# Cross attention of a two-layer decoder: loops over batch rows replaced by one unrolled order of alternating own and context calls

## The diff under test

CrossPrep, which prepared the next batch row, and the loops of the stage go; a class Cross takes their place, with all four rows unrolled: 32 calls, own and context by turns. The order of every piece of work is made once, as a list of slots (three for each key tile of a call), and all engines walk through it. During call n come the maxima and the chain of call n + 2, the three rows of the queries of call n + 1, and the output of call n - 1. The projection of a finished row runs inside the second call of the next, the next row's preparation in its first, second, fourth and eighth call. Jobs share the same three banks in turn, each bank with its own semaphores. ScalarE evicts the turned input, projections and turned output (VectorE before); VectorE evicts the values straight into place (before, ScalarE copied them there); VectorE splits the first own half of the first row, GpSimd the rest; own and context parts have store semaphores of their own, and the first row's own keys are stored and loaded before its second half is made. GpSimd adds the projection's bias to x ahead of time. The arithmetic and the sizes of the matmuls stay as they were.

```diff
--- before
+++ after
-class CrossPrep:
...
-        calls = [(own, 0), (own, 1), (con, 0), (con, 1), (con, 2), (con, 3), (own, 2), (own, 3)]
-        counts = (0, 0, 5, 5, 5, prep.STEPS - 15, 0, 0)
-        prep_at = [range(sum(counts[:i]), sum(counts[:i + 1])) for i in range(len(calls))]
-        at = Attention(k, sb, sem, bank, calls, prep, prep_at)
-        pr = Project(nc, k, sb, sem, bank, "pr", prep.ln.xT)
...
+        xa = Cross(nc, k, sb, ps, sem)
...
+class Cross:
...
+    RING = 3
+    CALLS = 2 * NG
+    SCALE = HD ** -0.5
+    RINGED = ("turn", "project", "context", "own V", "con V", "max", "row", "out", "yt", "proj")
+    def kind(self, n):
+        return self.con if n % 2 else self.own
+    def group(self, n):
+        return n % self.CALLS // 2
+    def buffer(self, n):
+        return self.group(n) % 2
+    def plan(self):
+        self.uses, self.job = 0, {}
+        self.start = self.enter(
+            [Job("stats", 0), Job("rstd", 0), Job("scale", 0)] + [Job("turn", 0, h) for h in range(KD)]
+            + [Job("project", 0, 0, a) for a in range(3)] + [Job("first split")]
+            + [Job("context", 0, 0, a) for a in range(4)] + [Job("own V", 0, v) for v in range(TT // 2)]
+            + self.maxima(0) + [Job("chain", 0)] + self.half_of(0, 1) + self.rows(0))
+        self.places = []
+        for n in range(B * self.CALLS):
+            slots = [[] for _ in range(3 * len(self.kind(n).tiles))]
+            b, m = divmod(n, self.CALLS)
+            last = b == B - 1
+            beside = []
+            if n == 0:
+                beside += self.maxima(1) + [Job("chain", 1)]
+            if n + 2 < B * self.CALLS:
+                beside += self.maxima(n + 2) + [Job("chain", n + 2)]
+            if n == 0:
+                beside[-9:-9] = self.rows(1)
+            extra = []
+            if m == 0:
+                extra += [Job("con V", b, v) for v in range(-(-CT // 2))]
+                if not last:
+                    extra += [Job("stats", b + 1), Job("rstd", b + 1)]
+            if m == 1 and not last:
+                extra += [Job("scale", b + 1)] + [Job("turn", b + 1, h) for h in range(KD)] + self.half_of(b + 1, 0)
+            if m == 1 and b:
+                extra = [Job("yt", b - 1, h) for h in range(KD)] + [Job("proj", b - 1, v) for v in range(2)] + extra
+            if m == 3 and not last:
+                extra += self.half_of(b + 1, 1)
+            if m == 7 and not last:
+                extra += [Job("own V", b + 1, v) for v in range(TT // 2)]
+            for at, job in enumerate(extra):
+                beside.insert((at + 1) * (len(beside) - at) // (len(extra) + 1) + at, job)
+            first = 3
+            for at, job in enumerate(beside):
+                slots[first + at * (len(slots) - first) // len(beside)].append(job)
+            if n:
+                slots[3].insert(0, Job("out", n - 1))
+                if m == 0:
+                    slots[3].insert(1, Job("y", b - 1))
+            if n and n + 1 < B * self.CALLS:
+                for at, job in enumerate(self.rows(n + 1)):
+                    slots[4 + at // 2].append(job)
+            self.places.append([self.enter(s) for s in slots])
+        self.end = self.enter([Job("out", B * self.CALLS - 1), Job("y", B - 1)]
+                              + [Job("yt", B - 1, h) for h in range(KD)] + [Job("proj", B - 1, v) for v in range(2)])
+    def maxima(self, n):
+        return [Job("max", n, j) for j in range(self.kind(n).NM)]
+    def rows(self, n):
+        return [Job("row", n, h) for h in range(4)]
+    def half_of(self, b, half):
+        return [Job("project", b, half, a) for a in range(3)] + [Job("context", b, half, a) for a in range(4)]
+    def enter(self, jobs):
+        for job in jobs:
+            if job.what in self.RINGED:
+                job.bank, job.turn = self.uses % self.RING, self.uses // self.RING
+                self.uses += 1
+            self.job[(job.what,) + job.at] = job
+        return jobs
+    def ring(self, job):
+        return self.bank[:, 4 + job.bank, :]
...
+    def store_half(self, sp, b, half):
+        sp.wait_ge(self.s_split, self.split_done(b, half, 0))
+        self.store(sp, b, half, self.own)
+        sp.wait_ge(self.s_split, self.split_done(b, half, 1))
+        self.store(sp, b, half, self.con)
+    def load(self, sp, n):
+        kind, g, u, b = self.kind(n), self.group(n), self.buffer(n), n // self.CALLS
+        if n >= 4:
+            sp.wait_ge(self.scored, self.pairs[n - 3])
+        sp.wait_ge(self.stored[kind][g // 2], (b + 1) * Split.STORES * 16)
+        Split.load_queries(sp, kind.dq, b, g, kind.q[u], kind.loaded[u])
+        Split.load_keys(sp, kind.dk, b, g, kind.k[u], kind.loaded[u])
+    def load_context(self, sp, b):
+        if b:
+            last = self.job[("con V", b - 1, -(-CT // 2) - 1)]
+            sp.wait_ge(self.ring_full[last.bank], last.turn + 1)
+        sp.dma_start(self.cT[:], self.ctxT[b]).then_inc(self.s_cT, 16)
...
+        sp.wait_ge(self.s_first, 4)
+        self.store(sp, 0, 0, self.own)
+        self.load(sp, 0)
+        sp.wait_ge(self.s_split, self.split_done(0, 0, 1))
+        self.store(sp, 0, 0, self.con)
+        self.load(sp, 1)
+        self.load(sp, 2)
+        self.load(sp, 3)
+        self.store_half(sp, 0, 1)
+        for b in range(B):
+            n = b * self.CALLS
+            if b < B - 1:
+                self.load_context(sp, b + 1)
+            self.load(sp, n + 4)
+            self.load(sp, n + 5)
+            if b < B - 1:
+                self.store_half(sp, b + 1, 0)
+            self.load(sp, n + 6)
+            self.load(sp, n + 7)
+            if b < B - 1:
+                self.store_half(sp, b + 1, 1)
+                for m in range(8, 12):
+                    self.load(sp, n + m)
...
+    def tensor(self, pe):
+        pe.wait_ge(self.s_w, 64)
+        for job in self.start:
+            self.pe_job(pe, job)
+        pe.wait_ge(self.own.s_const, 4)
+        pe.wait_ge(self.con.s_const, 4)
+        for n, slots in enumerate(self.places):
+            for kt in range(len(slots) // 3):
+                self.pe_scores(pe, n, kt, 0)
+                for job in slots[3 * kt]:
+                    self.pe_job(pe, job)
+                self.pe_scores(pe, n, kt, 1)
+                for job in slots[3 * kt + 1]:
+                    self.pe_job(pe, job)
+                if kt:
+                    self.pe_values(pe, n, kt - 1)
+                elif n:
+                    self.pe_values(pe, n - 1, len(self.kind(n - 1).tiles) - 1)
+                for job in slots[3 * kt + 2]:
+                    self.pe_job(pe, job)
+        self.pe_values(pe, B * self.CALLS - 1, CT - 1)
+        for job in self.end:
+            self.pe_job(pe, job)
...
+    def act_job(self, act, job):
+        what = job.what
+        if what == "rstd":
+            self.ln.rstd_of(act, job.at[0])
+        elif what in ("turn", "project", "context", "row", "yt"):
+            src, free = self.ring(job), self.ring_free[job.bank]
+            if what == "project" or what == "context":
+                b, half, a = job.at
+                piece = what == "context"
+                if half == 0 and b:
+                    act.wait_ge(self.s_split, self.split_done(b - 1, 1, piece))
+                elif half == 1:
+                    if b == 0 and not piece:
+                        act.wait_ge(self.s_first, 4)
+                    else:
+                        act.wait_ge(self.s_split, self.split_done(b, 0, piece))
+            act.wait_ge(self.ring_full[job.bank], job.turn + 1)
+            if what == "turn":
+                act.activation(self.ln.xT[:, job.at[1], :], src, ACT.Copy).then_inc(free, 1)
+            elif what == "project":
+                act.activation(self.full[:, a * T:(a + 1) * T], src, ACT.Identity,
+                               bias=self.bcol[:, half, a:a + 1]).then_inc(free, 1)
+            elif what == "context":
+                at, N = self.con.chunks[a]
+                act.activation(self.full[:, 3 * T + at:3 * T + at + N], src[:, 0:N], ACT.Identity,
+                               bias=self.bcol[:, half, 3:4]).then_inc(free, 1)
+            elif what == "row":
+                n, h = job.at
+                act.activation(self.kind(n).q[self.buffer(n)][Heads.ROWS:Heads.FULL, h, :],
+                               src[Heads.ROWS:Heads.FULL, :], ACT.Copy).then_inc(free, 1)
+            else:
+                act.activation(self.prT[:, job.at[1], :], src, ACT.Copy).then_inc(free, 1)
+    def scalar(self, act):
+        act.preload_act_table_set(EXP_LN)
+        act.wait_ge(self.s_w, 64)
+        for job in self.start:
+            self.act_job(act, job)
+        for n, slots in enumerate(self.places):
+            for kt in range(len(slots) // 3):
+                self.act_weigh(act, n, kt, 0)
+                for job in slots[3 * kt]:
+                    self.act_job(act, job)
```

(92 more changed lines are left out.)

322 lines of the change are left out of this document (added).

## The computation

```python
# x: the layer norm of one batch row's tokens; 16 heads of 16 features
scale = np.float32(1.0 / np.sqrt(D))
q = _heads(x @ Wq + bq); k = _heads(x @ Wk + bk); v = _heads(x @ Wv + bv)
att = jnp.einsum('bhqd,bhkd->bhqk', q, k) * scale
att = jnp.where(causal[None, None], att, -jnp.inf)
y = jnp.einsum('bhqk,bhkd->bhqd', jax.nn.softmax(att, axis=-1), v)
qc = _heads(x @ Wcq + bcq); kc = _heads(cross_input @ Wck + bck); vc = _heads(cross_input @ Wcv + bcv)
attc = jnp.einsum('bhqd,bhkd->bhqk', qc, kc) * scale
y = y + jnp.einsum('bhqk,bhkd->bhqd', jax.nn.softmax(attc, axis=-1), vc)
return y @ Wp + bp
```

## The kernel as it stood

| | |
|---|---|
| median of 3 runs | 3546.73 us (3538.58 to 3547.42) |
| the profiled execution | 3543.75 us, span 3542.0 us |
| TensorE matmul busy in the span | 2867.7 us (81%) |
| VectorE busy | 1964.5 us (55%) |
| ScalarE busy | 1215.9 us (34%) |
| mean granted TensorE clock | 0.887 |
| the cross-attention stage, 2055 to 3378 us of the span | 1323 us; TensorE 1096.0, VectorE 796.3, ScalarE 595.1, GpSimd 203.9 us busy |

### One profiled run, no edit

The page is one execution under the profiler, slowest core; times in us unless marked ns, Lnnn a source line. Parts: engine busy times, 40 slices in busy tenths (PEclk is TensorE's granted clock), DMA queues, the critical chain, the costliest instruction groups (busy, mean ns, idle before and its releaser), DMA issues. The chain is left out here.

```text
span 3542.0 us, 44726 instructions
## 1 busy us (share of the span) xinstructions
PE 2867.7 (81%) x14956; PEld 1644.7 (46%) x14956; DVE 1964.5 (55%) x3786; ACT 1215.9 (34%) x1990; POOL 423.6 (12%) x234
## 2 busy tenths in 40 slices
PE   5888888988796699935877846987979798988968
PEld 4666666666465588822323222333323333332336
DVE  5667666666455111144666525754766576476575
ACT  2233233233132122202344501554345344635720
POOL 0000000000111311113233052112022011200000
PEclk8999999999797799966889976999789889988979
DMA  1000000000205555421221124214030421222000
GB/s 41 14 12 16 13 11 16 13 12 8 82 1 101 171 187 185 155 74 54 54 62 31 49 75 102 51 33 102 19 74 11 101 49 34 67 43 37 1 26 24
DMA packets 158545, 196.02 MB, mean 55 GB/s; under 512 B 21340, under 2 KB 138728, under 8 KB 158376
## 3 DMA queue, kind: packets, MB, share of 16 engines
q1 hardware_dynamic: 154632, 183.57, 19.8%
q0 software_dynamic: 3744, 10.26, 0.8%
HBM read 140.36 MB, written 53.43 MB: 55 GB/s over the span
## 5 line engine op out<-in xcount | busy, mean ns | idle before, releaser
L1810 DVE TENSOR_REDUCE xa_at_part<-xa_bank 128x1 f32<-128x400 f32 (+5 forms) x1280 | 624.2, 550 | 212.7 <-PE xa_bank L1665 114.7
L1903 ACT ACTIVATE xa_at_pr<-xa_bank 128x1024 f32<-128x1024 f32 (+3 forms) x544 | 495.4, 948 | 522.1 <-PE xa_bank L1696 329.1
L1665 PE MATMUL xa_bank<-xa_con_k,xa_con_q 96*128 96x400 bf16 (+1 forms) x1024 | 336.1, 380 | 68.6 <-DMA xa_con_k<-con_k_parts 48.4
L1665 PEld LDWEIGHTS xa_bank<-xa_con_k,xa_con_q 96*128 96x128 bf16 x1024 | 93.2, 101 | 379.2 <-DVE xa_at_part L1810 281.0
L1696 PE MATMUL xa_bank<-xa_con_q,xa_con_k 99*128 99x512 bf16 (+1 forms) x832 | 250.2, 391 | 5.1 <-ACT xa_at_pr L1903 3.9
L1718 PE MATMUL xa_bank<-xa_at_pr,xa_con_V 128*32 128x512 f32 (+1 forms) x1664 | 232.4, 625 | 0.0
L1810 DVE TENSOR_REDUCE sa_at_part<-sa_bank 128x1 f32<-128x512 f32 x256 | 158.7, 681 | 46.2 <-PE sa_bank L1665 46.1
L1471 ACT ACTIVATE ex_hT<-ex_bank,ex_b 128x256 f32<-128x256 f32 x184 | 77.1, 470 | 306.0 <-PE ex_bank L1313 306.0
L411 PE MATMUL ga_bank<-ga_X,ga_kTn 128*128 128x256 f32 x768 | 175.3, 381 | 0.0
L1903 ACT ACTIVATE sa_at_pr<-sa_bank 128x1024 f32<-128x1024 f32 x128 | 125.3, 1023 | 136.0 <-PE sa_bank L1696 135.6
L1313 PE MATMUL ex_bank<-ex_xgT,ex_W 128*128 128x256 f32 x736 | 165.3, 383 | 0.9 <-DVE ex_xgT L1411 0.9
(11 more groups left out here) (411 smaller groups left out, 4810.7 us busy)
## 6 DMA issues: line engine op xcount, KB each, us to landing
ex_W<-in_ex_w SPq DMA_DIRECT2D x46, 1024.0 KB, 5.4
con_k_parts<-xa_parts SPq DMA_DIRECT2D x24, 400.2 KB
xa_con_k<-con_k_parts SPq DMA_DIRECT2D x16, 600.4 KB, 10.0
ga_w<-in_ga_w SPq DMA_DIRECT2D x16, 448.0 KB
xa_con_k<-con_k_parts SPq DMA_DIRECT2D x16, 400.2 KB, 10.8
sa_q_parts<-sa_parts SPq DMA_DIRECT2D x48, 128.0 KB
sa_sa_q<-sa_q_parts SPq DMA_DIRECT2D x16, 384.0 KB, 3.9
own_q_parts<-xa_parts SPq DMA_DIRECT2D x48, 128.0 KB
```

What stands on the lines that cost most here:

```text
L1665: mm = pe.matmul(dst[:, 0:N], c.kind.q[c.u][0:Heads.ROWS, h, t * P:(t + 1) * P], c.kind.k[c.u][0:Heads.ROWS, h, at:at + N], start=True, st ...
L1810: dve.reduce_max(self.part[:, t, h, chunk:chunk + 1], self.bank[:, 4 + side % self.SIDES, 0:N], axis=AX).then_inc(self.side_free, 1)
L1903: act.activation(self.pr[0:kn, pair % self.PROBS, :, 0:hi - lo], self.bank[0:kn, r:r + 2, 0:hi - lo], ACT.Exp, scale=self.SCALE).then_inc( ...
```

## Timing with the edit

Change in run time: -6.0%.

The kernel takes 3330.45 us (median of 4 runs, 3325.06 to 3334.34) against 3545.97 us before: ratio 0.9395, 95% interval 0.9376 to 0.9414, so 215 us are gone. The profiled execution took 3334.34 us, with a span of 3332.6 us at a mean granted clock of 0.919. Everything outside cross attention is as long as before; the stage runs from 2055 to 3168 us, 1113 us instead of 1323. The first exponential starts at 2119 us instead of 2160.

A forecast was written before the change was run, and what follows sets the result against it. The prediction took cross attention to be bound by TensorE and the places where it stands still; 35 (opening) + 85 (idle time) + 55 (clock) = 175 us, from 3547 to about 3372, taken as 3378 us, range 3310 to 3455.

The forecast's parts named there:

- TensorE, and the places where it stands still, bound the stage: Cross-attention body: of 1218 us TensorE is busy 1056.7, with 161 us without a matmul and a mean granted clock of 0.88.
- The chain leaves the call boundary: Body: maxima two calls ahead remove TensorE's 32.7 us wait for the chain and, behind it, VectorE's 163.3 us for turned output.
- Context loads get an own call to hide in: Body: context key loads, with 48.4 us of waits, five of some 10 us, get an own call to hide in.
- The seam between batch rows becomes ordinary slots: Body, between batch rows: the seam, 18 us with 10 us of matmuls at one of them, becomes ordinary slots.
- The opening gives 35 us: Stage opening: storing and loading own keys at once saves some 35 of TensorE's 44 us wait; context keys still pass through DRAM.
- 85 us of idle time: Body: about 85 of the 161 us without a matmul come back.
- 55 us of clock: Body: granted clock at 0.93 instead of 0.88, worth about 55 us.
- It ends slower if each of 200 evictions on ScalarE holds TensorE for an exponential: ScalarE and shared banks: about 1 us for each of 200 evictions eats the gain, about 3572 us; slower had chance 0.05.

## Afterwards

### Why the prediction was right

**The main cause.** The gain comes from the order of the calls: own and context by turns, with maxima and chain two calls ahead. With the old order and maxima one call ahead, and the rest of the change in place but for the slots of the next row's preparation (unrolled, shared slots, evictions on ScalarE, short opening), the kernel took 3538.3 us, 0.9991 (0.998 to 1.0002) of the time before. From there the new order, with maxima two calls ahead but the chain still at the end of a call, took 3475.1 us, 63 us less, and the chain a call earlier, with maxima in the slots to the end of a call, gave the other 145 us to 3330.45. These steps are taken one after another in one sequence; in another sequence single parts may measure differently.

**TensorE, and the places where it stands still, bound the stage.** Right. The trace of the changed kernel has 80 us less idle time in the body (161.3 to 81.5) and 89 us less busy time (1056.7 to 967.5), with the granted clock at 0.97 instead of 0.88. VectorE's busy time (767 to 733 us) and ScalarE's (588 to 607) moved little.

**The chain leaves the call boundary.** Right, and the largest term. With the chain put back behind the last maximum the kernel took 3507.65 us, 177 more, with TensorE waiting 80.2 us for it in 30 waits. With the maxima ended earlier, so that the chain had room, it still took 3475.1 us, although that wait was down to 20.7 us: then the end of every call has no maxima left to feed TensorE and VectorE, which at one such end left VectorE idle for ten us. So a chain at the boundary was paid here either as a wait or as an empty stretch; that the empty stretch makes up the rest of the 145 us is read from the timeline and was not tried alone. With only the rows at the boundary the kernel took 27 us more. The prediction had named TensorE's 32.7 us of waits for the chain and the 163.3 us that VectorE waited for the output of a call, but not the empty stretch. Nor had it seen where the 32.7 us came from: in the kernel before, 21.6 of them are six waits behind chains that took 4.8 to 5.9 us beside GpSimd's splitting, as in

```profile
2741.16 3.25 POOL L2331 TENSOR_TENSOR xa_full<-xa_full,xa_parts 128x1601 f32<-128x1601 f32 x1
2741.36 3.09 DVE L1825 CAST xa_at_m<-xa_at_rest 128x16 bf16<-128x16 f32 x1
...
2744.73 1.54 PE L1678 MATMUL xa_bank<-c_identb,xa_at_m 128*3 128x128 bf16 x13 [2.86 <-DVE xa_at_m L1827]
```

No run moved the splitting away from the chain in the kernel before.

**Context loads get an own call to hide in.** Right: TensorE waits 2.3 us for context keys instead of 48.4, and with the old order in the unrolled kernel 58.6. This is part of the 63 us of the order.

**The seam between batch rows becomes ordinary slots.** Right, and small: with the projection of a finished row in one piece again the kernel took 21 us more.

**The opening gives 35 us.** Undersized: with only the opening put back (both halves of the heads stored before anything is loaded) the kernel took 3378.0 us, 47.5 more. I had kept a part of the 43.9 us wait for the context keys, but with the old opening in the changed kernel that wait was 57.6 us, against 20.3 with the new one.

**In the body, 85 us of idle time and 55 us of clock.** The 85 stand beside 80 in the trace. They were not worked out item by item, so the fit is in part luck: the waits for the chain and for context keys went down by 78.8 us, while TensorE now waits 19.9 us for the eviction of a call's output (3.1 before). The clock's 55 were the term that was mis-sized: 89 us of busy time went, as the clock rose to 0.97 and not to 0.93. The Trainium skill, TensorE: Matmul & The Clock Gate, section What's actually happening, has two rates of the array's clock, the lower one after idleness. The trace agrees on the two rates: two scores of 512 columns take 0.60 us in a filled stretch at a granted clock of 1.00, and 1.06 us at 0.50 at the emptied end of a call. The clock fell there behind two pauses of TensorE of 0.62 and 1.17 us, not behind one long standstill. But the terms of idle time and clock are not to be told apart by such a sum. With the chain at the end of a call and TensorE's waits for it filled with products that nobody reads, the clock rose from 0.85 to 0.93 and the time fell by 14 us only (3507.65 to 3493.95), nearer 45 if the some 30 us by which the filling outlasted the waits are taken off (an estimate). How much of the 215 us is the clock's own is not settled; that run suggests that closing the gaps matters more than keeping the clock up across them.

**It ends slower if each of 200 evictions on ScalarE holds TensorE for an exponential.** This did not happen. With the 72 evictions back on VectorE the kernel took 3333.62 us, ratio 0.9409 (0.9392 to 0.9427) against 0.9395 (0.9376 to 0.9414): no difference that can be measured. The other 128, copies of rows, were on ScalarE before the change too; in the body of the changed kernel no wait of TensorE's products for them is recorded.

**What stays open.** The unrolled kernel in the old order has a body of 1262 us, the kernel before one of 1218, which just eats the short opening. Some 17 of these 44 us are longer waits for context keys and products that stood in the opening before; the two differ in several more things (own values written at the seam, one list of slots for all engines), and none was tried alone. So the 63 us between the old order and the new may hold something of those too.

### What to carry to other kernels

When a call needs a short serial chain before it can start, try to prepare it two calls ahead, not one: one ahead, either TensorE waited for the chain at the boundary here (177 us slower), or the work that feeds it ended early and left an empty stretch (145 us slower). If buffers forbid two ahead, look at the order of calls first: with the two kinds by turns a buffer of context keys is wanted again four calls on instead of two, which also hid its loads here. Look too at what else runs beside the chain: GpSimd's long instructions stretched it from some 0.8 to 4.9 us (next section). A trace's split into idle time and time at a low clock is not a split of causes; the wait has to be taken away to see its price.

### What the runs showed of the hardware

A cast of 128x16 elements on VectorE, 0.18 us as a rule, took up to 3.1 us while GpSimd split keys. Two engines' rows from the timeline of the kernel with the chain put back at the end of a call:

```profile
2613.70 3.22 POOL L2936 TENSOR_TENSOR xa_full<-xa_full,xa_parts 128x1601 f32<-128x1601 f32 x1
...
2615.20 1.76 DVE L2763 CAST xa_m<-xa_mx 128x16 bf16<-128x16 f32 x1
2616.99 0.17 DVE L2765 TENSOR_TENSOR xa_rest<-xa_mx,xa_m 128x16 f32<-128x16 f32 x1
2617.00 2.88 POOL L2938 TENSOR_TENSOR xa_parts<-xa_full,c_one 128x1601 bf16<-128x1601 f32 x1
2617.20 2.72 DVE L2767 CAST xa_m<-xa_rest 128x16 bf16<-128x16 f32 x1
2619.95 0.19 DVE L2769 TENSOR_TENSOR xa_m<-xa_rest,xa_m 128x16 bf16<-128x16 f32 x1
```

Each cast ends within 0.1 us of the GpSimd instruction beside which it began (2616.96 after 2616.92, 2619.92 after 2619.88): it lasted until that one had ended. The Trainium skill, SBUF — State Buffer, section Who interferes with whom, has casts as instructions of VectorE that can contend with GpSimd for a shared pair of ports, where the later one blocks until the first has finished; the trace agrees. The four steps of the chain shown here take 4.9 us (2615.20 to 2620.14) instead of some 0.8. Subtractions of the chain, 0.18 us as a rule, were stretched in the same way elsewhere: to 3.22 us in the kernel whose chain stands at the end of a call behind maxima that end earlier, and to 2.77 us in the kernel before. In the changed kernel the casts are as long at times (mean 0.70 us for the second one), but no engine waits for them.
